# One fp32 product in place of three split products for the 64-row matmuls of a fused convolution, attention and expert kernel

## What was changed

Queries, keys and normalised rows stay one fp32 tile each, and so do the weights of encoder, values and up. ScalarE copies the normalised rows from PSUM and frees the bank; VectorE's and GpSimd's splits of these tiles go. Each group of three fp32r matmuls becomes one fp32 matmul. Scores wait for the sines, the encoder for the copied rows. The experts keep their three products. The declarations of the tiles and the waits that guard them change accordingly and are left out here.

```diff
-            def key_remainder(eng, g):
-
-                eng.wait_ge(feature_hi_ready, 2 * g + 1)
-                G.tensor_tensor(key_lo[:, :], feature["k"][:, :], key_hi[:, :].bitcast(fp32), ALU.subtract)\
-                    .then_inc(feature_ready, 1)
...
-            def normed_high(eng, s, job, i):
-
-                wait_full(eng, job, i)
-                S.activation(normed_hi[s][:, :], bank[BANK_OF[job]][:, :], ACT.Copy).then_inc(normed_hi_ready[s], 1)
...
-                    normed_high(eng, 1, "attn_in", i)
+                    copy_out(eng, normed[1][:, :], "attn_in", i)
...
-                    normed_high(eng, 2, "ffn_in", i)
+                    copy_out(eng, normed[2][:, :], "ffn_in", i)
...
-            def split_features(g):
-
-                dve.wait_ge(sine_ready, 2 * g + 1)
-                V.tensor_copy(key_hi[:, :], feature["k"][:, :]).then_inc(feature_hi_ready, 1)
-                dve.wait_ge(sine_ready, 2 * g + 2)
-                V.tensor_copy(query_hi[:, :], feature["q"][:, :]).then_inc(feature_hi_ready, 1)
-                dve.wait_ge(feature_hi_ready, 2 * g + 2)
-                V.tensor_tensor(query_lo[:, :], feature["q"][:, :], query_hi[:, :].bitcast(fp32),
-                                ALU.subtract).then_inc(feature_ready, 1)
...
-            def normed_low(eng, s, job, i):
-
-                eng.wait_ge(normed_hi_ready[s], i - (LAG_FEATURES if s == 1 else LAG_ATTEND) + 1)
-                b = BANK_OF[job]
-                V.tensor_tensor(normed_lo[s][:, :], bank[b][:, :], normed_hi[s][:, :].bitcast(fp32), ALU.subtract)\
-                    .then_inc(free[b], 1)
...
-                        eng.wait_ge(feature_ready, 2 * (i - LAG_ATTEND) + 2)
+                        eng.wait_ge(sine_ready, 2 * (i - LAG_ATTEND) + 2)
...
-                    products = ((key_hi, query_hi), (key_hi, query_lo), (key_lo, query_hi))
+                    key, query = feature["k"], feature["q"]
...
-                        for m, (key, query) in enumerate(products):
-                            for half in range(2):
-                                rows = slice(half * D, (half + 1) * D)
-                                b = BANK_OF[f"scores{seq}_{half}"]
-                                last = T.matmul(bank[b][:, at], key[rows, first:first + P], query[rows, first:end],
-                                                start=(m == 0), stop=(m == 2))
...
+                        for half in range(2):
+                            rows = slice(half * D, (half + 1) * D)
+                            b = BANK_OF[f"scores{seq}_{half}"]
+                            last = T.matmul(bank[b][:, at], key[rows, first:first + P], query[rows, first:end],
+                                            start=True, stop=True)
...
-                    products = ((up_hi, normed_hi), (up_lo, normed_hi), (up_hi, normed_lo))
...
+                        T.matmul(bank[b][:, :], up_w[rows, cols], normed[2][rows, :], start=True, stop=True)\
+                            .then_inc(full[b], 1)
...
-                    eng.wait_ge(normed_hi_ready[1], i - LAG_FEATURES + 1)
+                    wait_taken(eng, "attn_in", i)
...
-                    products = ((kq_hi, normed_hi), (kq_lo, normed_hi), (kq_hi, normed_lo))
...
+                        T.matmul(bank[b][:, :], kq_w[rows, :], normed[1][rows, :], start=True, stop=True)\
+                            .then_inc(full[b], 1)
...
-                    products = ((normed_hi, v_hi), (normed_hi, v_lo), (normed_lo, v_hi))
...
+                            last = T.matmul(bank[b][:, s * D:(s + 1) * D], normed[1][rows, s * P:(s + 1) * P], v_w[rows, :],
+                                            start=True, stop=True)
```

More of the change, by code:

```diff
@@ L127, in build @@
         centre = sb("centre", [P, P])
-        kq_hi = sb("kq_hi", [P, P], fp32r)
-        kq_lo = sb("kq_lo", [P, P], fp32r)
+        kq_w = sb("kq_w", [P, P])
         v_raw = sb("v_raw", [P, D])
[L131 to L134, removed]
+        v_w = sb("v_w", [P, D])
+        up_w = sb("up_w", [P, HIDDEN])
         down_hi = sb("down_hi", [P, 2, EXPERTS * D], fp32r)
@@ L170, in build @@
         squares = {s: scaled[s][:, :, :, :].rearrange("p s h d -> p (s h) d") for s in (1, 2)}
-        normed_hi = {s: sb(f"normed_hi{s}", [P, HALF], fp32r) for s in (1, 2)}
-        normed_lo = {s: sb(f"normed_lo{s}", [P, HALF], fp32r) for s in (1, 2)}
+        normed = {s: sb(f"normed{s}", [P, HALF]) for s in (1, 2)}
         hidden = sb("hidden", [P, GT * P])
@@ L176, in build @@
         feature = turn
-        key_hi, key_lo = (sb(f"key_{part}", [P, HALF], fp32r) for part in ("hi", "lo"))
-        query_hi, query_lo = (sb(f"query_{part}", [P, HALF], fp32r) for part in ("hi", "lo"))
         value = sb("value", [P, GT, D])
@@ L249, in build @@
         rstd_ready = {s: sem(f"rstd_ready{s}") for s in (1, 2)}
-        normed_hi_ready = {s: sem(f"normed_hi_ready{s}") for s in (1, 2)}
         encode_begun = sem("encode_begun")
@@ L255, in build @@
         sine_ready = sem("sine_ready")
-        feature_hi_ready = sem("feature_hi_ready")
-        feature_ready = sem("feature_ready")
         scores_begun = sem("scores_begun")
@@ L273, in build @@
         chain_setup = sem("chain_setup")
-        LN_STEPS, SOFT_STEPS, ADD_STEPS, SETUP_STEPS = 6, 7, 8, 11
+        LN_STEPS, SOFT_STEPS, ADD_STEPS, SETUP_STEPS = 6, 7, 8, 8
         ZEROED, CONSTS_EARLY, CONSTS, FEATURE_LOADS, FFN_LOADS = 5, 6, 8, 23, 23
@@ L476, in body @@
                     gather(eng, i + 1, 1, i)
-                if runs(i, LAG_FEATURES):
-                    key_remainder(eng, i - LAG_FEATURES)
                 if ffn:
@@ L704, in split_feature_weights @@
                 dve.wait_ge(s_centred, 1)
[L705 to L710, removed]
+                V.tensor_copy(kq_w[:, :], bank[7][:, 0:P]).then_inc(s_weights_ready, 1)
+                V.tensor_copy(v_w[:, :], bank[7][:, P:P + D]).then_inc(s_weights_ready, 1)
             def split_ffn_weights():
                 dve.wait_ge(s_ffn_loads, 16 * FFN_LOADS)
-                link(V.tensor_copy(up_hi[:, :], bank[7][:, P + D:P + D + HIDDEN]))
-                V.tensor_tensor(up_lo[:, :], bank[7][:, P + D:P + D + HIDDEN], up_hi[:, :].bitcast(fp32), ALU.subtract)\
-                    .then_inc(s_weights_ready, 1)
+                V.tensor_copy(up_w[:, :], bank[7][:, P + D:P + D + HIDDEN]).then_inc(s_weights_ready, 1)
                 for c in range(2):
@@ L833, in body @@
                         V.tensor_copy(window_t[:, n, 0:HALF], bank[BANK_OF[job]][:, :]).then_inc(free[BANK_OF[job]], 1)
-                    split_features(i - 1 - LAG_FEATURES)
                 if attend:
@@ L847, in body @@
                 if early(i):
-                    normed_low(eng, 1, "attn_in", i)
                     wait_taken(eng, "conv_tok", i)
@@ L854, in body @@
                 split_high(0, 2)
-                if features and not early(i):
-                    normed_low(eng, 1, "attn_in", i)
                 split_low(0)
@@ L932, in body @@
                     picks(5)
[L933 to L938, removed]
                 if conv:
@@ L1063, in scores @@
                         at = slice(0, SEQ) if part == 0 else slice(SEQ, SEQ + P)
-                        for m, (key, query) in enumerate(products):
-                            for half in range(2):
-                                rows = slice(half * D, (half + 1) * D)
-                                b = BANK_OF[f"scores{seq}_{half}"]
-                                last = T.matmul(bank[b][:, at], key[rows, first:first + P], query[rows, first:end],
-                                                start=(m == 0), stop=(m == 2))
-                                if m == 2 and part == 1:
-                                    last.then_inc(full[b], 1)
+                        for half in range(2):
[3 more added lines that the diff above has]
+                                            start=True, stop=True)
+                            if part == 1:
+                                last.then_inc(full[b], 1)
                 def retrieve():
@@ L1096, in up @@
                     cols = slice(part * P, (part + 1) * P)
-                    products = ((up_hi, normed_hi), (up_lo, normed_hi), (up_hi, normed_lo))
[L1098 to L1104, removed]
+                    for half in range(2):
+                        rows = slice(half * D, (half + 1) * D)
+                        b = BANK_OF[f"up{2 * part + half}"]
+                        T.matmul(bank[b][:, :], up_w[rows, cols], normed[2][rows, :], start=True, stop=True)\
+                            .then_inc(full[b], 1)
                 def convolve():
@@ L1139, in encode @@
                     eng.sem_inc(encode_begun, 1)
-                    products = ((kq_hi, normed_hi), (kq_lo, normed_hi), (kq_hi, normed_lo))
[L1141 to L1150, removed]
+                    for half in range(2):
+                        rows = slice(half * D, (half + 1) * D)
```

(11 more changed lines are left out.)

## What the kernel has to compute

```python
h = conv9(emb[clip(x + (-4..4))]) + b                    # 9 rows of 64 -> 64
n = layernorm(h)
kp, qp = (tanh(tanh(n @ w1 + b1) @ w2 + b2) * pi for key and query)   # 64 -> 64 -> 32
value = n @ vw + vb                                      # 64 -> 64
h = h + sum over 32 phases of (cumsum(cos kp * value) * cos qp
                             + cumsum(sin kp * value) * sin qp) / sqrt(32 * position)
n = layernorm(h)
H = gelu(n @ W1 + b1)                                    # 64 -> 256
p = softmax(H @ Wg + bg); e = argmax(p)                  # 8 experts
h = h + p[e] * (H @ Wd[e] + bd[e])                       # 256 -> 64
```

## The kernel as it stood

| what | value |
| --- | --- |
| median of 3 runs | 618.12 us (617.44 to 620.28) |
| the profiled execution's own time | 618.83 us |
| its span in the profile | 616.8 us |
| busy: PE, DVE, POOL, ACT | 557.7, 475.0, 410.9, 343.6 us |
| mean granted TensorE clock | 0.963 of 2.4 GHz |
| PE busy, 0 to 100 us and 550 to 617 us | 69.02 and 45.35 us |
| normed_lo on DVE | 32 times, mean 685 ns |
| key_hi, query_hi, query_lo on DVE | 16 times each, mean 426, 542 and 907 ns |
| key_lo on POOL | 16 times, mean 1312 ns |
| share of the chain that ended last: PE, ACT, DVE | 72%, 10%, 8% |

### One profiled run, no edit

How to read it: one execution, slowest core, us unless ns; L and a number is a source line. 1 busy time by engine, 2 the same in 40 slices (tenths; PEclk the granted TensorE clock), 3 DMA queues, 4 the chain that set the end, 5 groups by cost and what they waited for, 6 DMA issues and landing times.

```text
span 616.8 us, 11628 instructions
## 1 busy us (share of the span) xinstructions
PE 557.7 (90%) x3690; PEld 378.7 (61%) x3690; DVE 475.0 (77%) x969; ACT 343.6 (56%) x563; POOL 410.9 (67%) x435
## 2 busy tenths in 40 slices
PE   2775889999999999999999999999999999887774
PEld 2443647576766766675757677676767576554543
DVE  4025557698997979797989889797979798889663
ACT  1434557566666566575757566665657566543230
POOL 6560443777777777777777777777788755527446
PEclk9995879999999999999999999999999999999878
DMA  5751222314032323233140413232322300000000
GB/s 155 202 149 34 78 78 59 96 22 117 33 102 68 94 77 94 77 79 91 39 125 11 117 49 94 77 94 77 84 86 59 111 19 0 1 18 16 3 17 18
DMA packets 32890, 43.45 MB, mean 70 GB/s; under 512 B 24422, under 2 KB 24678, under 8 KB 32870
## 3 DMA queue, kind: packets, MB, share of 16 engines
q0 software_dynamic: 10240, 37.76, 21.2%
q1 hardware_dynamic: 22630, 5.43, 4.1%
HBM read 38.98 MB, written 4.19 MB: 70 GB/s over the span
## 4 chain that ended last, share of the span: by engine, by line
PE 72%; ACT 10%; DVE 8%; issue 4%; POOL 3%; DMA 2%; POOLq 0%; ACTq 0%; DVEq 0%
PE bank L1025 27%; PE bank L1000 10%; PE bank L1010 10%; PE bank L1102 5%; PE bank L984 4%; PE bank L1165 4%; PE bank L1237 3%; ACT L594 3%; ACT act L583 3%; PE bank L1148 2%; POOL window L428 2%; PE bank L1068 2%; PE bank L976 2%; DMA window<-in_emb,start 1%; ACT normed_hi L515 1%
## 5 line engine op out<-in xcount | busy, mean ns | idle before, releaser
L428 POOL DMA_INDIRECT window<-in_emb,start x128 | 129.5, 1012 | 38.7 <-issue 36.3
L462 POOL TENSOR_TENSOR add<-picked 128x512 f32<-128x512 f32 x64 | 85.2, 1332 | 75.9 <-DVE picked L777 62.7
L1025 PE MATMUL bank<-down_hi,act_hi 128*128 128x512 f32 x256 | 108.5, 424 | 3.2 <-DVE logits L875 2.0
L1025 PE MATMUL bank<-down_lo,act_hi 128*128 128x512 f32 x256 | 102.1, 399 | 0.0
L1025 PE MATMUL bank<-down_hi,act_lo 128*128 128x512 f32 x256 | 101.8, 398 | 0.0
L777 DVE TENSOR_TENSOR picked<-bank,weight 128x512 f32<-128x512 f32 x128 | 86.6, 686 | 19.3 <-PE bank L1025 14.0
L523 ACT ACTIVATE window_t<-bank 128x512 f32<-128x512 f32 (+1 forms) x156 | 86.2, 593 | 27.2 <-PE bank L1000 26.9
L1000 PE MATMUL bank<-ident,window 128*128 128x128 f32 (+1 forms) x640 | 94.7, 290 | 6.6 <-DMA window<-in_emb,start 4.1
L1000 PEld LDWEIGHTS bank<-ident,window 128*128 128x128 f32 (+1 forms) x640 | 73.7, 149 | 23.1 <-issue 7.5
L444 POOL TENSOR_TENSOR rstd<-variance,minus_half 128x8 f32<-128x8 f32 x32 | 55.2, 1725 | 35.3 <-DVE variance L750 35.2
L1010 PE MATMUL bank<-window_t,conv_wt 128*64 128x512 f32 (+1 forms) x320 | 72.9, 602 | 1.5 <-ACT window_t L523 0.8
(11 more groups left out here) (159 smaller groups left out, 1070.1 us busy)
## 6 DMA issues: line engine op xcount, KB each, us to landing
out_h<-result SPq DMA_DIRECT2D x16, 256.0 KB
window<-in_emb,start POOLq DMA_INDIRECT x128, 3.9
picked<-in_wd SPq DMA_DIRECT2D x2, 256.0 KB
picked<-in_bd SPq DMA_DIRECT2D x16, 2.0 KB
picked<-in_conv_w SPq DMA_DIRECT2D x1, 144.0 KB
conv_wt<-in_conv_w SPq DMA_DIRECT2D x1, 128.0 KB
picked<-in_w SPq DMA_DIRECT2D x2, 64.0 KB
x_rows<-in_x SPq DMA_DIRECT2D x1, 64.0 KB, 1.9
```

The costliest lines, as they stand in the source:

```text
L428: eng.indirect_dma_start(out=window[:, t, 0:WINDOW], out_offset=None, in_=emb, in_offset=bass.IndirectOffsetOnAxis(ap=start8[:, t:t + 1], ...
L462: chain(G.tensor_tensor(add4[:, :, :], picked[:, two, 0:4 * D], picked[:, two, 4 * D:8 * D], ALU.add))
L1025: last = T.matmul(bank[b][:, :], a[:, k, cols], w[:, k, :], start=(k == 0 and n == 0), stop=(k == 1 and n == 2))
```

## On the chip

Faster: a run takes 1.4% less time than it did.

The changed kernel takes 610.19 us (median of 6 runs, 607.77 to 610.63) against 617.78 us before (6 runs, 615.73 to 620.73). By the medians that is 7.6 us or 1.2% faster. The ratio measured over the runs is 0.9859, with a 95% interval of 0.9837 to 0.9881, or 1.4% faster; it is not the ratio of these two medians. The profiled execution took 610.40 us, with a span of 608.5 us.

What follows compares the result with a forecast made beforehand. TensorE was taken to set the steady time, with 14 full iterations staying within about 5 us of before; fill and drain were to lose some 4 us, giving 614 us, with a range of 604 to 624 us.

Steps and rivals of the forecast that it cites:

- TensorE bounds the steady stretch, and an iteration stays within 0.4 us: Steady stretch: TensorE busy 99.56 of 100 us; an iteration stays within 0.4 us, 14 full iterations within about 5 us.
- Up and encoder: Each iteration, up twice and encoder once: one fp32 product loses some 0.15 us each against three fp32r, 0.45 us together.
- scores were to stay: Scores, each of two sequences: 0.74 us as fp32r, about 0.72 us as fp32, so nothing changes.
- values were to gain 0.3 to 0.5 us: Values, full iterations: 16 records take 0.9 to 1.2 us against 1.46 us for 24 weight loads and issues.
- An fp32 pair of 64 rows and 512 columns: TensorE: estimated at two rounds of 0.48 us, 0.96 us, if the two row halves run side by side.
- The relief of VectorE buys almost nothing in the steady stretch: Steady stretch: splits leaving VectorE (about 3.2 us an iteration) and GpSimd (1.3 us) buy almost nothing, as TensorE sets the time.
- The fill and the drain lose "some 4 us in all": Fill and drain, where TensorE waits for others: the chain loses weights' remainders, rows' remainder and features' split, some 4 us.
- The rows' remainder: Fill and drain: its removal takes 0.69 us, twice, off the chain.
- The weights' remainders: Fill and drain: they leave the chain, as part of some 4 us in all; no size of their own given.
- The features' split: Fill and drain: its removal takes about 2 us off the chain.

## Review

### Why the prediction was right in direction and too small in size

The forecast was 614 us, some 4 us or 0.7% faster, with nearly all of it from the fill and the drain. Measured was 610.19 us, 7.6 us faster by the medians and 1.4% by the ratio measured over the runs. The time lies inside the stated range; the gain is about twice as large.

The main cause of the measured outcome is a wait in the fill of the pipeline. In the first iteration with features the encoder could not write its PSUM bank until VectorE had made the remainder of the rows that stood there, and VectorE made that remainder only behind eight splits of the experts' weights. The encoder began 4.66 us after the transposes of its rows; with the change it begins after 1.40 us, because ScalarE's copy alone completes the rows and frees the bank. When the encoder of the changed kernel was made to wait in that iteration for the splits of the experts' weights, it began after 3.79 us, and the time rose from 609.09 to 614.03 us: 4.9 of the 9.9 us between the two versions on that chip. Taken out of the kernel before by moving one line, with every product left alone, the wait gave 2.9 us (618.95 to 616.05 us).

The second part is the values in the fill. From their start to the start of the phases behind them, the first two feature iterations took 3.86 and 3.69 us before and 2.19 us each after. With the values alone as one product it was 3.06 and 2.19 us, and the kernel took 616.90 us in place of 618.95 us.

**TensorE bounds the steady stretch, and an iteration stays within 0.4 us: right.** Its period went from 33.63 to 33.52 us. Up and encoder were forecast to lose some 0.15 us each and lost 0.17 us; scores were to stay and went from 0.74 to 0.75 us; values were to gain 0.3 to 0.5 us and gained 0.42 us. An fp32 pair of 64 rows and 512 columns does run side by side in two rounds, 0.96 us in all. The Trainium skill, page "FP8 and Floating Point Precision", section "TensorE Precision Notes", says that true fp32 takes four passes through the array. The trace agrees: 0.96 us for an fp32 pair against steps of 0.23 us between fp32r pairs.

**The relief of VectorE buys almost nothing in the steady stretch: right in size, but not for every split.** With the scores alone unsplit, which takes about 1.9 us an iteration off VectorE, the period was 33.70 us against 33.63 us, and the kernel took 618.37 us against 618.44 us. With the values alone as one product the period stayed at 33.62 us, because the next window transposes then waited 0.6 us for copies that stood behind VectorE's softmax. In the full change the values' saving is used up by the dearer encoder and by a later copy of the retrieved rows, and the dearer up and scores are paid by two waits that are gone: 0.4 us an iteration for the bank that the rows' remainder freed, and 0.2 us for VectorE's masked scores. This is read from two traces; no run took these two waits out alone.

**The fill and the drain lose "some 4 us in all": the step that failed.** The sum was too small, and two terms of it show why. The rows' remainder was entered with its own duration, 0.69 us, twice. Its price in the first feature iteration was its place in VectorE's order, 3.26 us. The Trainium skill, page "TensorE: Matmul & The Clock Gate", section "Architectural detail: the array is 16× 32×32, not 1× 128×128", states that VectorE's queue is a strict FIFO. The trace agrees: the remainder's input was complete at 46.47 us, and it began at 48.83 us, when the last split of weights was ending. The cheaper values were booked for full iterations alone and entered the fill with nothing; there they gave 3.2 us in the profile, together with the clock. The weights' remainders were worth 0.6 us: the rows' transposes came 2.35 us behind the product that centres the weights, not 2.93 us. The features' split, entered with about 2 us, gave nothing by the medians when it alone was taken out. And the drain gave nothing in the full change: the stretch from the thirteenth gate product to the end went from 115.67 to 116.06 us.

**TensorE's clock in the fill was not in the sum.** With the encoder's wait put back into the changed kernel, the clock fell to 1.2 GHz during the wait, and encoder and values took 2.08 and 1.97 us at that clock; without it 1.13 and 1.11 us at 2.4 GHz. From the start of the encoder to the start of the phases that is 6.50 us against 5.22 us, so that 2.4 us of wait and 1.3 us of slower products make 3.7 of the 4.9 us. In the kernel before, the clock had fallen ahead of the encoder already. The moved line left it so (6.88 us from encoder to phases with and without it) and gave back little more than the wait itself.

What stays open: the kernel before with the remainder moved and the values as one product came to 614.02 us, and the full change is some 4 us below that. Twelve steady periods of 0.11 us are 1.3 us of it. The rest lies in the fill (51.92 us from the product that centres the weights to the first gate product with those two parts, 47.00 and 47.91 us in the two profiles of the full change). There 0.6 us come up to the rows' transposes, 1.1 us from there to the encoder, and 0.9 and 0.7 to 0.9 us from values to phases in the first two feature iterations. The two profiles of the full change differ in the steps behind that by up to 1.6 us, so what is left there is not settled.

### What to carry to other kernels

An instruction that leaves a critical chain is worth its wait, not its duration: look up when its input was ready and when it began, in each phase of the pipeline and the first iterations above all. Look up too what its end sets free: here it was the bank, not the data, that the next product waited for first. In a tuned steady loop, cheaper products on the busiest engine and relief of its neighbour can each be worth nothing alone, as the saved time turns into the next wait. Before rewriting arithmetic, try the order: here one moved line gave 2.9 of the 9.9 us that the whole change gave on the same chip.

### What the runs showed of the hardware

Values with 64 columns cost less as one fp32 product than as three fp32r ones: 1.04 us for 16 records against 1.46 us for 24. At 512 columns it is the other way round, 0.96 against 0.79 us. Scores of 256 and 128 columns are even, 0.75 against 0.74 us.

The same kernel met different clocks in its fill: 0.97 and 0.76 between 60 and 80 us in two executions of the changed kernel, whose spans are 608.5 and 610.4 us. Of these 1.9 us, 1.15 us arose ahead of the product that centres the weights (it starts at 43.17 and 44.32 us), and 0.91 us between it and the first gate product. No run shows how much of either is the clock's, but a difference of some 2 us between single profiles of this kernel need not come from a change.
